# A four-layer graph kernel: signals per graph, two input tiles, broadcast loads of bias rows, a new order of steps and 74 warm-up products

## The edit

Every step of the plan has a new place and every product a new bank. The warm-up list has 74 places in place of 70, 59 of them ahead of the first pair's second layer (51 before).

```diff
 PLAN = {
-    "xt_loaded": [120, 707, 2486, 3015, 3766, 4316, 4877, 5477],
+    "xt_loaded": [120, 312, 624, 905, 2285, 2844, 3065, 3468],
-    "xp": [721, 2493, 3022, 3933, 4370, 5101, 5859, 7629],
+    "xp": [705, 1944, 2329, 2851, 3246, 3837, 5458, 8159],
-    "xpT_turned": [1479, 2918, 4742, 6756, 8711, 11488, 13965, 16339],
+    "xpT_turned": [967, 2515, 3979, 6090, 7627, 11521, 13612, 15069],
...
-        6, 50, 94, 138, 182, 226, 270, 314, 358, 402, 446, 490, 534, 578, 622, 666, 942, 966, 989, 1012, 1035,
-        1058, 1082, 1105, 1128, 1245, 1268, 1373, 1396, 1419, 1443, 1529, 1552, 1575, 1599, 1823, 1846, 1870,
-        1893, 1916, 2731, 2755, 2778, 2878, 2968, 2991, 3170, 3194, 3217, 3240, 3263, 23428, 23452, 23475,
-        23498, 23521, 23544, 23568, 23591, 23614, 23637, 23849, 23872, 23895, 24684, 24707, 24731, 24754,
-        24777, 24800],
+        6, 50, 94, 138, 182, 226, 270, 314, 358, 402, 446, 490, 534, 578, 622, 656, 666, 700, 710, 754, 798,
+        842, 853, 886, 897, 930, 941, 974, 985, 1017, 1029, 1040, 1063, 1556, 1579, 1602, 1626, 1649, 1672,
+        1695, 2121, 2144, 2167, 2190, 2213, 2237, 2260, 2283, 2306, 2638, 2661, 2685, 2708, 2731, 2754, 2777,
+        2801, 2824, 2847, 22663, 22687, 22710, 22733, 22756, 22779, 22803, 22826, 22849, 22872, 23072, 23095,
+        23118, 24011, 24035],
 }
-PARTS = {"y12": 2, "y12_read": 2, "y0": 2, "y0_read": 2, "hid": 2, "hid_read": 2, "hid_relu": 2, "rz": 2,
+PARTS = {"x1": 2, "x2": 2, "x3": 2, "x4": 2, "res1": 2,
+         "stats0": 2, "stats1": 2, "stats2": 2, "stats3": 2,
+         "y12": 2, "y12_read": 2, "y0": 2, "y0_read": 2, "hid": 2, "hid_read": 2, "hid_relu": 2, "rz": 2,
...
-        xt_in = sb("xt_in", [P, NC, G, P])
+        xt_in = [sb(f"xt_in{k}", [P, NC, G, P]) for k in range(2)]
-        xT0_hi, xT0_lo = sb("xT0_hi", [P, NC, G, P], F32R), sb("xT0_lo", [P, NC, G, P], F32R)
+        xT0_hi = [sb(f"xT0_hi{k}", [P, NC, G, P], F32R) for k in range(2)]
+        xT0_lo = [sb(f"xT0_lo{k}", [P, NC, G, P], F32R) for k in range(2)]
...
+            def once_v_1_step(n, p):
+                sp.dma_start(vec1[:, :], v1.partition_broadcast(P)).then_inc(sem("v_1"), 16)
...
+            def once_v_3_step(n, p):
+                sp.dma_start(vec3[:, :], v3.partition_broadcast(P)).then_inc(sem("v_3"), 16)
...
             def xt_loaded_step(n, p):
-                wait(sp, "xT0_hi", p)
-                wait(sp, "xT0_lo", p)
+                wait(sp, "xT0_hi", p - 1)
+                wait(sp, "xT0_lo", p - 1)
+                wait(sp, f"xt{p % 2}_loaded", p // 2, 16)
...
             def normalise(k, n, dst):
                  for g in range(G):
-                    last = act.activation(dst[:, g, :], res[k][:, g, :], ACT.Identity,
-                                          scale=rstd[k][:, g:g + 1], bias=shift[k][:, g:g + 1])
-                last.then_inc(sem(f"x{k + 1}"), 1)
+                    act.activation(dst[:, g, :], res[k][:, g, :], ACT.Identity, scale=rstd[k][:, g:g + 1],
+                                   bias=shift[k][:, g:g + 1]).then_inc(sem(f"x{k + 1}"), 1)
...
             def layer_stats(k, n):
-                wait(dve, f"res{k}", n)
-                for g in range(G):
-                    last = dve.bn_stats(stats[k][:, g, :], res[k][:, g, :])
-                last.then_inc(sem(f"stats{k}"), 1)
+                for g in range(G):
+                    wait(dve, f"res1_{g}" if k == 1 else f"res{k}", n)
+                    dve.bn_stats(stats[k][:, g, :], res[k][:, g, :]).then_inc(sem(f"stats{k}"), 1)
...
             def pxT_step(n, p):
-                wait(pe, "x1", n)
-                wait(pe, "prop_read", n)
                 claim("pxT", n)
-                for c in range(NC):
-                    for g in range(G):
+                for g in range(G):
+                    wait(pe, f"x1_{g}", n)
+                    if g == 0:
+                        wait(pe, "prop_read", n)
+                    for c in range(NC):
...
-            def once_b1_step(n, p):
...
-                claim("b1", 1)
-                spread("b1", 0, 1, 0, HID).then_inc(sem("v_out"), 1)
...
-            def once_b2k_step(n, p):
...
-            def once_v3a_step(n, p):
...
-                claim("v3a", 1)
-                spread("v3a", 0, 3, 0, 2 * D).then_inc(sem("v_out"), 1)
...
-            def once_v3b_step(n, p):
...
-                claim("v3b", 1)
-                spread("v3b", 0, 3, 2 * D, D).then_inc(sem("v_out"), 1)
```

More of the change, by code:

```diff
@@ L35 @@
 W0, W1, W2, W3 = NC * D + NC * P, NC * HID + NK * D + 2 * NK, 4 * NC * D + 3 * NC, NC * D + 2 * NC * D + NC
-VROW = 4 * D + 2
+VROW = 3 * D + 2
 BANKS = 8
@@ L73 @@
     "att_3": "masked_3",
-    "conv": "res1",
+    "conv": "res1_1",
     "prop": "prop_read",
@@ L79 @@
     "bp": "bp_read",
[L80 to L83, removed]
+    "bk": "bk_bc",
     "w2_sum": "w2_f",
@@ new lines @@
+    "once_w_0": [168],
+    "once_ones_r": [183],
+    "once_z3_ones": [188],
+    "once_v": [216],
+    "inc": [324, 740, 2132, 2913, 3573, 4337, 4990, 6155],
+    "edge_n": [356, 771, 2163, 3055, 3664, 4460, 5021, 6186],
+    "edge_w": [389, 805, 2110, 3048, 3698, 4628, 5055, 6453],
+    "edge_0": [405, 891, 2271, 3105, 3714, 4541, 5071, 6236],
+    "once_w_1": [408],
+    "xT0_hi": [416, 697, 1911, 2636, 2811, 3158, 3414, 4005],
+    "edge_1": [431, 974, 2439, 3208, 3840, 4635, 5121, 6261],
@@ new lines @@
+    "inc_b": [451, 994, 2459, 3228, 3860, 4655, 5141, 6281],
+    "once_v_3": [456],
+    "xT0_lo": [487, 768, 2136, 2707, 2916, 3306, 3485, 4076],
+    "once_w_2": [504],
+    "prop": [516, 1059, 2559, 3388, 4154, 4848, 5688, 6578],
+    "once_wp_hi": [547],
+    "x0_loaded": [552, 2766, 4156, 5782, 8390, 10788, 13242, 15265],
+    "once_wp_lo": [620],
+    "once_bp": [628],
+    "prop_read": [631, 1206, 2690, 3563, 4247, 4940, 5794, 6670],
+    "once_bp_read": [669],
+    "once_c_lo": [680],
@@ new lines @@
+    "xp": [705, 1944, 2329, 2851, 3246, 3837, 5458, 8159],
+    "deg_inv_0": [713, 1458, 2835, 3617, 4581, 6220, 6346, 7161],
+    "once_w_3": [787],
+    "once_v_1": [835],
+    "xp_read": [888, 2380, 3900, 5980, 7533, 10585, 13413, 14979],
+    "deg_inv_1": [947, 1478, 2855, 3637, 4601, 6240, 6366, 7181],
+    "node_r": [967, 1708, 2875, 3657, 4621, 6321, 6386, 7201],
+    "xpT_turned": [967, 2515, 3979, 6090, 7627, 11521, 13612, 15069],
+    "xpT_hi": [1030, 2578, 4058, 6272, 7690, 11584, 13717, 15144],
@@ new lines @@
+    "once_w1_hi": [1091],
+    "xpT_lo": [1093, 2672, 4145, 6393, 7779, 11725, 13858, 15837],
+    "once_beta_turned": [1132],
+    "once_gamma_h": [1187],
+    "once_w1_lo": [1200],
+    "xpT_read": [1235, 2743, 4276, 6465, 7850, 11961, 13939, 15909],
+    "once_w2_sum": [1305],
+    "once_beta_w2": [1325],
+    "gate_arg": [1379, 1630, 9163, 10436, 14076, 16607, 19546, 21130],
+    "gate": [1469, 9097, 10314, 13996, 16267, 19089, 20982, 23021],
+    "xcT": [1479, 2756, 4230, 6507, 8924, 11809, 13953, 16423],
@@ new lines @@
+    "once_w2_f": [1498],
+    "xcT_read": [1569, 2864, 4325, 6597, 9015, 12011, 14049, 16542],
+    "once_w2_hi": [1642],
+    "scores0_0": [1647, 2994, 4614, 6738, 9698, 12107, 14211, 16772],
+    "scores0_1": [1712, 3059, 4679, 6831, 9792, 12173, 14277, 16881],
+    "once_wk0_hi": [1737],
+    "once_w2_lo": [1751],
+    "once_u": [1781],
+    "once_wk12_hi": [1791],
+    "mask_0": [1864, 3148, 4749, 6901, 9862, 12271, 14349, 16951],
+    "once_bk": [1879],
+    "once_wk12_lo": [1904],
+    "mask_1": [1924, 3395, 4809, 6961, 9931, 12330, 14408, 17070],
@@ new lines @@
+    "once_bk_read": [1964],
[3 rows of a table added]
+    "once_u_col": [2102],
+    "tanh_1": [2114, 3592, 5133, 7285, 10218, 12600, 14598, 17260],
+    "once_wk0_lo": [2197],
+    "headsT": [2234, 3742, 5295, 7405, 10344, 12810, 14718, 18233],
+    "once_hbqk": [2254],
+    "once_wlr_hi": [2263],
+    "headsT_read": [2359, 3863, 5456, 7533, 10473, 12985, 14906, 18354],
+    "once_wqk_hi": [2409],
+    "heads": [2471, 4023, 5600, 7714, 10581, 13057, 15112, 18507],
+    "once_wlr_lo": [2499],
[8 rows of a table added]
+    "once_wqk_lo": [3088],
@@ new lines @@
+    "pxT": [3156, 4759, 6417, 8748, 11565, 13656, 16334, 19218],
+    "x1_rest": [3183, 5348, 6858, 10334, 12336, 15218, 16426, 19339],
+    "pxT_hi": [3265, 4867, 6526, 8857, 11674, 13889, 16443, 19327],
+    "pxT_lo": [3335, 4930, 6609, 8920, 11784, 14017, 16547, 19390],
[6 rows of a table added]
+    "once_e_const": [3959],
+    "hid_stats": [3966, 5509, 7976, 9513, 12980, 14853, 17669, 20032],
[6 rows of a table added]
+    "hid_mv": [4324, 5639, 8307, 9692, 13158, 15038, 17799, 20163],
[5 rows of a table added]
+    "conv": [4921, 6651, 10016, 11880, 14842, 16035, 19000, 21238],
[16 rows of a table added]
@@ new lines @@
+    "si_hi": [6478, 8255, 11885, 13729, 16697, 18462, 20768, 22432],
+    "y0_bias": [6489, 8082, 11864, 13548, 16696, 18356, 20773, 22326],
+    "si_col": [6497, 8274, 12061, 13758, 16849, 18507, 20787, 22476],
```

(189 more changed lines are left out.)

155 lines of the change are left out of this document (19 added, 136 removed), and 208 rows, old and new, of tables (BANK, PLAN).

## What the kernel has to compute

```python
x = _layernorm(x + _L0_gnn_ref(x, adj, ...))   # 8 heads: relu(tanh(adj * (Xc Xp^T)) Xp)
x = _layernorm(x + _L1_gnn_ref(x, adj, ...))   # hypergraph conv 256->512, relu, norm, conv 512->256, + x
x = _layernorm(x + _L2_gnn_ref(x, adj, ...))   # relu(sum_k (T^k x) Wk + bk), T from exp(leaky_relu) * adj
x = _layernorm(x + _L3_gnn_ref(x, adj, ...))   # gated x, sigmoid(QK) scores * adj, normalised, relu
```

## Baseline

| | before |
|---|---|
| time, median of 3 runs (lowest to highest) | 279.98 us (279.97 to 280.01) |
| the profiled execution: its time | 280.24 us |
| its span, slowest core (all cores) | 278.4 us (273.4 to 278.4) |
| TensorE busy | 258.1 us, 93% |
| VectorE busy | 235.1 us, 84% |
| ScalarE busy | 163.1 us, 59% |
| GpSimd busy | 98.0 us, 35% |
| chain that ended last | PE 53%, DVE 27%, issue 9%, ACT 7%, POOL 3% |

### Profiler output for the unedited kernel

One profiled execution on the slowest core, in us unless ns is written; L12 is line 12 of the kernel. 1 busy time (PEld: TensorE's weight loads), 2 busy tenths in 40 slices (PEclk: granted clock), 3 DMA queues, 4 the chain that ended last, 5 costly groups with the idle time before them and its releaser, 6 DMA issues.

```text
span 278.4 us, 5695 instructions; the slowest of 8 cores (273.4 to 278.4 us)
## 1 busy us (share of the span) xinstructions
PE 258.1 (93%) x1988; PEld 223.3 (80%) x1988; DVE 235.1 (84%) x663; ACT 163.1 (59%) x332; POOL 98.0 (35%) x134
## 2 busy tenths in 40 slices
PE   7999998999998999999989999989998999999860
PEld 5878887898896889789967888978987989887750
DVE  2442799978997898999899999999979999989593
ACT  3145746665475675687558775577655665554631
POOL 3103244241624160154451504352264163451441
PEclk9965999999999999999999999999999999999995
DMA  6970221131010010001110100000100001001102
GB/s 164 269 266 4 75 75 41 40 77 40 1 41 0 2 38 2 0 4 39 40 38 0 41 0 12 28 4 0 41 0 0 2 0 38 4 2 38 40 0 75
DMA packets 7268, 11.00 MB, mean 40 GB/s; under 512 B 580, under 2 KB 5700, under 8 KB 6984
## 3 DMA queue, kind: packets, MB, share of 16 engines
q1 hardware_dynamic: 7240, 10.64, 12.3%
HBM read 8.54 MB, written 2.10 MB: 38 GB/s over the span
## 4 chain that ended last, share of the span: by engine, by line
PE 53%; DVE 27%; issue 9%; ACT 7%; POOL 3%; POOLq 0%; ACTq 0%; DVEq 0%
PE psum L1575 28%; PE psum L1901 6%; DVE stats L1011 3%; PE psum L1585 2%; DVE shift L1043 2%; POOL rstd L560 2%; PE psum L1791 2%; DVE wts L1230 2%; ACT wts L691 2%; DVE att L1029 1%; DVE res L1159 1%; PE psum L1819 1%; PE psum L1663 1%; PE psum L1965 1%; PE psum L1632 1%
## 5 line engine op out<-in xcount | busy, mean ns | idle before, releaser
L560 POOL TENSOR_TENSOR rstd<-var_eps,minus_half 128x2 f32<-128x2 f32 x32 | 23.6, 738 | 42.3 <-DVE var_eps L1037 41.7
L1901 PE MATMUL psum<-ones_r 128*128 128x512 f32 x70 | 23.4, 476 | 2.0 <-DVE ones_r L1445 2.0
L691 ACT ACTIVATE x<-res,shift,rstd 128x256 f32<-128x256 f32 x32 | 17.5, 598 | 10.8 <-DVE shift L1043 10.6
L1029 DVE TENSOR_TENSOR att<-psum,adjT 128x512 f32<-128x512 f32 x32 | 20.4, 679 | 4.0 <-PE psum L1640 4.0
L1575 PE MATMUL psum<-wk_hi,xT_hi 128*128 128x258 f32 (+1 forms) x64 | 23.0, 359 | 0.7 <-DVE res L1159 0.7
L1575 PE MATMUL psum<-wk_hi,xT_lo 128*128 128x258 f32 (+1 forms) x64 | 21.6, 338 | 0.0
L1575 PE MATMUL psum<-wk_lo,xT_hi 128*128 128x258 f32 (+1 forms) x64 | 21.6, 338 | 0.0
L1901 PEld LDWEIGHTS psum<-ones_r 128*128 128x128 f32 x70 | 15.0, 230 | 5.6 <-DVE ones_r L1445 2.0
L1575 PE MATMUL psum<-w_hi,zT_hi 128*128 128x256 f32 x64 | 18.9, 295 | 0.3 <-DVE zT_lo L1006 0.2
L691 ACT ACTIVATE wts<-wts,shift,rstd 128x256 f32<-128x256 f32 x24 | 13.0, 600 | 10.4 <-DVE shift L1043 10.4
L1575 PE MATMUL psum<-w_hi,zT_lo 128*128 128x256 f32 x64 | 18.0, 281 | 0.0
(11 more groups left out here) (209 smaller groups left out, 890.0 us busy)
## 6 DMA issues: line engine op xcount, KB each, us to landing
xt_in<-in_xt SPq DMA_DIRECT2D x8, 256.0 KB, 3.2
x<-in_x SPq DMA_DIRECT2D x8, 256.0 KB, 2.8
out<-wts SPq DMA_DIRECT2D x8, 256.0 KB, 2.1
wts<-in_w SPq DMA_DIRECT2D x1, 1028.0 KB, 11.9
wts<-in_w SPq DMA_DIRECT2D x1, 1027.0 KB, 7.9
adjT<-in_adj_t SPq DMA_DIRECT2D x8, 128.0 KB, 3.9
wts<-in_w SPq DMA_DIRECT2D x1, 769.0 KB, 12.0
wts<-in_w SPq DMA_DIRECT2D x1, 384.0 KB, 3.6
```

The source lines that it names most:

```text
L560: pool.tensor_tensor(rstd[k][:, :], var_eps[k][:, :], minus_half[:, :], ALU.pow) \
L691: last = act.activation(dst[:, g, :], res[k][:, g, :], ACT.Identity, scale=rstd[k][:, g:g + 1], bias=shift[k][:, g:g + 1])
L1029: dve.tensor_tensor(att[p % 2][:, q, :, :, :], ps(f"att_{q}", p).rearrange("p (g c n) -> p g c n", g=G, c=NC), adjT[p][:, :, :].unsqueeze( ...
L1901: pe.matmul(ps("warm_up", p), ones_r[:, :], ones_r[:, :].unsqueeze(1).to_broadcast([P, 4, P]), start=True, stop=True)
```

## A guess before measuring

TensorE was taken to bound the kernel almost everywhere. From 280.0 us: less 1.5 (products), less 3.5 (clock), plus 1 (warm-ups), less 2 (middle), less 1.5 (tail) gives 272.5 us, range 267.0 to 277.5.

## Timing with the edit

New time over old: 0.9746, so faster.

| | before | after |
|---|---|---|
| time, median of 4 runs (lowest to highest) | 280.00 us (279.97 to 281.75) | 272.57 us (272.53 to 272.61) |
| the profiled execution: its time | 280.24 us | 272.56 us |
| span, slowest core (all cores) | 278.4 us (273.4 to 278.4) | 270.4 us (269.0 to 270.4) |
| TensorE busy | 258.1 us, 93% | 256.9 us, 95% |
| VectorE busy | 235.1 us, 84% | 230.8 us, 85% |

The ratio of the times is 0.9746, with a 95% interval from 0.9705 to 0.9787; by the medians the change is 7.4 us faster. In some executions the cores of one die show a lower granted clock than the others and the kernel takes some per cent longer; such executions are left out of the ratios and of the medians of the experiments.

The account below looks back on a forecast made before the run.

Parts of the forecast that it names:

- the opening: Start of the kernel, low clock between 10 and 30 us: products 1.5 us and clock 3.5 us gained, warm-ups 1 us against.
- the tail: End of the kernel, where 270 to 280 us holds no matmul: 1.5 us to be taken back.
- the middle: TensorE's idle time, 1.76 us in 40, some 9 us over the middle: 2 us to be taken back.
- TensorE bounds the kernel: Almost everywhere TensorE sets the time: from 140 to 180 us it is busy 38.24 of 40 us.
- 1.5 for the products: Opening, 13.49 to 16.37 us: about half the passes of five spread products go, two broadcast loads take over, some 1.5 us.
- 3.5 for the clock: Opening, core 2: less clock lost, with warm-ups running densely ahead of the first projection's turning, some 3.5 us.
- 1 against for warm-ups: Ahead of the first pair's second layer: eight more warm-ups at 0.50 us, up to 4 us, partly in waits, 1 us lost.
- lose no more clock than core 4 does now: Opening: core 2, slowest at mean clock 0.963, was to lose only what core 4 (0.985) loses, some 3.5 us gained.
- Signals and early inputs: Middle: a signal per graph starts consumers half a pair earlier, two input tiles free the input early; 2 us back.
- The other side: Opening: doubled warm-ups hold TensorE while the clock still halves, 4 us more, new order gives nothing, 282.5 us; slower 0.09.

## Review

### Why the prediction was right in the time and wrong in its parts

The change makes the kernel 7.4 us faster, 280.00 to 272.57 us; 272.5 us was forecast. That the sum came out so close was luck: the opening gave 1.4 us in place of 4 and the tail 0.9 in place of 1.5, and the middle made up for both with 5.65 in place of 2.

**The cause.** Three parts of the change bring the gain, priced in the order in which they were added. Broadcast loads in place of spread products, put into the old kernel alone, took it to 277.28 us: 2.7 us by the times, about 3.5 us (2.9 to 4.1 by the interval) against the old kernel run beside it. For the slowest core that is mostly the clock: in the opening it lost 6.8 us to half clock before and 1.7 with the loads. The new order with its eight more warm-ups, with these loads but one input tile and signals per pair, took 277.23 us: nothing on balance, as it takes the idle time out of the middle and is as much later when the middle begins. Signals per graph on top of that gave 2.7 us (277.23 to 274.55), two input tiles another 2.0 (274.55 to 272.57). Taken away from the finished change alone, the signals were worth 2.15 us by the times and 1.2 by the ratios to the old kernel. Signals and tiles were not tried under the old order, so whether they need the new one is open.

**TensorE bounds the kernel.** This held: it is busy for 95% of the span after, and 99.5% from 70 to 220 us (149.25 of 150).

**The opening, forecast at 4 us in all (1.5 for the products, 3.5 for the clock, 1 against for warm-ups).** By work done at 50 us it gained 1.4 us. The step that failed is that the slowest core would "lose no more clock than core 4 does now". These are the windows of 5 us with a clock below 1.00: three of core 2 before, two of core 4 before, two of core 1 after (the clock is the third number from the end).

```profile
15.00:20.00 5.00, 5.00 (x18) 3.42 (x15) 2.10 (x7) 2.16 (x6) 0.00 (x0) 0.55 0.87 305
20.00:25.00 5.00, 5.00 (x23) 4.78 (x22) 2.35 (x6) 2.33 (x4) 2.36 (x1) 0.50 0.04 12
25.00:30.00 5.00, 5.00 (x42) 3.89 (x42) 1.03 (x3) 3.86 (x8) 0.61 (x1) 0.59 0.00 0
```

```profile
15.00:20.00 5.00, 5.00 (x21) 3.73 (x19) 2.77 (x7) 2.51 (x7) 0.00 (x0) 0.70 0.92 311
20.00:25.00 5.00, 5.00 (x55) 4.35 (x57) 3.74 (x6) 3.94 (x8) 2.41 (x1) 0.96 0.05 17
```

```profile
25.00:30.00 5.00, 5.00 (x22) 4.24 (x22) 3.89 (x9) 2.90 (x5) 3.23 (x3) 0.63 0.33 94
30.00:35.00 5.00, 5.00 (x45) 3.60 (x45) 1.20 (x5) 1.72 (x4) 0.00 (x0) 0.68 0.11 30
```

Five microseconds times one minus the clock, added up, is the time that a core lost: 6.8 us on core 2 before, 1.7 on core 4 before, 3.45 on core 1 after. So the slowest core still loses twice what core 4 did. The low stretch did not go, it moved: from 25 to 30 us every core of the change is between 0.58 and 0.81, behind the two-column products and the last spread product at 23.4 to 27.1 us. The old kernel with the loads alone did reach the level that was forecast: its slowest core lost 1.7 us there, no core more. The size of the clock term, 3.5 us, was nearly right all the same (6.8 - 3.45 = 3.35). That only 1.4 us is left of the opening is the doing of the new order together with its eight more warm-ups. By the busy time to come at 50 us (without the warm-ups of the end), the loads alone gained 3.5 us in the old kernel (206.9 to 203.4), the new order with these loads lost 4.2 (to 207.6), 1.7 of them to the clock, and signals and tiles took 2.1 back (to 205.5). How the rest of the loss divides between order and warm-ups, and what the spread products cost apart from the clock, no run separates.

The warm-ups were called doubled; the change has 59 of them in the opening against 51. They were priced at 0.50 us, which is their time at the half clock; at the full clock they take 0.23. In the opening they occupy TensorE for 19.13 us after and 18.38 before, 0.75 us more. With every second one out the slowest core took 272.6 to 273.9 us, so what they are worth to the time is not settled.

**The middle, forecast at 2 us.** It gave 5.65 us of idle time between 50 and 220 us, and not for the reason given. The forecast stretched the idle time of one window to some 9 us; there were 6.46. Signals and early inputs were to take 2 us of it; without both TensorE was still busy for 148.5 of 150 us from 70 to 220 us, so the order fills it. Before, most of the waits there were for VectorE, as the waits of TensorE from 70 to 220 us show (us in total, times, longest us), first before, then after:

```profile
PE psum L1575 <- DVE att L1029: 1.4, 2, 0.9
PE psum L1663 <- DVE att L1029: 1.3, 1, 1.3
PE psum L1575 <- DVE pxT_lo L1006: 0.9, 1, 0.9
PE psum L1575 <- DVE res L1159: 0.7, 1, 0.7
```

```profile
PE psum L1755 <- DVE z_lo L999: 0.3, 1, 0.3
PE psum L1873 <- DVE res L1256: 0.2, 1, 0.2
```

VectorE has hardly less to do there (140.36 and 140.01 us). The waits for its masks (`att`) and splits (`pxT_lo`) are gone. The two tiles do give time, but ahead of 70 us: with one tile the work to come at 50 us was 1.1 us more, and the idle time from 50 to 70 us 0.65 us in place of 0.06.

**The tail, forecast at 1.5 us.** TensorE stands still behind 220 us for 10.65 us before and 10.66 after, with four warm-ups less, so idle time and warm-ups together fall by 0.9 us, from 15.0 to 14.1. That is the signals: with every consumer waiting for both graphs again, it was 15.2 us.

**The other side, 282.5 us, if the clock fell in spite of the warm-ups.** The clock did fall in spite of them, on all cores. It did not cost 4 us more than before, since before the fall had cost more: 6.8 us on core 2 and 5.15 on core 0, against 3.45 on the slowest core after.

### What to carry to other kernels

The slowest of eight cores sets the time, so a stretch in which the granted clock differs from core to core is priced by its worst core: look at every core's clock before counting what leaves the stretch. It need not be the same core in every execution. Idle time taken out of the middle of an in-order schedule is a gain only if as much work was done when the middle begins; compare the busy time still to come at one moment, beside the idle time behind it. When a buffer is taken away in an experiment, move its loads and splits too, or the run prices the engine that stands behind them.

### What the runs showed of the hardware

The granted clock fell while TensorE was never idle by the profile. Core 2 of the kernel before was busy for 5.00 of 5.00 us from 20 to 25 us at 0.50, the lower of the two levels, 1.2 GHz. In the kernels before and after, products with one row or two columns stood ahead of the fall: spreads at 13.5 to 16.4 us before, two-column products and a spread at 23.4 to 27.1 us after. Such products are not always followed by a fall: with the loads in the old kernel, core 2 ran the spreads that were left at 13.6 to 15.1 us and two-column products at 17.5 to 19.3 us, and its clock stayed at 1.00 up to 50 us. With fewer spreads in the old kernel the long low stretch was gone. That it is their narrowness, and not the evictions that went with them, is argued only. The Trainium skill, page "TensorE: Matmul & The Clock Gate", section "Part 1: The HAM clock gate (the "warmup" mystery)", says that the clock has a throttled and a full state and that activity releases the throttle. The trace agrees with the two levels: in windows of 1 us core 2 of the kernel before is at 0.50 in every one from 16 to 29 us and at 1.00 at 30 us. It also shows that a busy share of 1.00 in the profile does not tell which of the two is granted.

How long the clock stays low differs between cores that run the same program on the same kind of data: before, core 1 was back at 1.00 from 20 us on, while cores 0 and 2 were at 0.50 up to 25 us and beyond. In other executions of the same kernel it was other cores: 0 and 3 in one, 4 and 6 in another, and in one none (277.18 us).

The bank of a product that nobody reads matters: with every second warm-up of the opening out, the same 15 warm-ups at the end, in bank 0 in place of bank 2, took the kernel from 273.35 to 278.83 us (4.3 us by the ratios to the old kernel). On the slowest core they waited there for VectorE for 3.4 us in all.
